# Moving eight score maxima out of the V projection, with one bias product per pair of tiles and products of zeros among ten maxima

**Profiler page.** The page is one execution under the profiler, slowest core; times in us unless marked ns, Lnnn a source line. Parts: engine busy times, 40 slices in busy tenths (PEclk is TensorE's granted clock), DMA queues, the critical chain, the costliest instruction groups (busy, mean ns, idle before and its releaser), DMA issues.

```text
span 1453.7 us, 24804 instructions
## 1 busy us (share of the span) xinstructions
PE 1345.2 (93%) x9528; PEld 816.8 (56%) x9528; DVE 1000.3 (69%) x1287; ACT 878.6 (60%) x1635; POOL 630.8 (43%) x1001
## 2 busy tenths in 40 slices
PE   6989999999999997589977999979999999999798
PEld 5977744444444446546656997743444444445698
DVE  6755479999999964375544644556999999992522
ACT  3446458888888863433225634315888888887442
POOL 3544337444444443511134515533856565565120
PEclk9899789999999998799998999876999999999999
DMA  7101445654556403000000003432433354531101
GB/s 269 5 1 55 157 122 118 146 112 96 114 113 126 89 25 104 1 0 1 0 0 30 1 1 119 149 83 56 101 94 101 95 122 111 117 88 34 41 16 44
DMA packets 77306, 111.13 MB, mean 76 GB/s; under 512 B 21589, under 2 KB 51031, under 8 KB 76791
## 3 DMA queue, kind: packets, MB, share of 16 engines
q0 software_dynamic: 31968, 51.42, 17.4%
q1 hardware_dynamic: 44500, 57.29, 12.2%
q10 hardware_dynamic: 720, 0.83, 0.2%
HBM read 77.09 MB, written 27.66 MB: 72 GB/s over the span
## 4 chain that ended last, share of the span: by engine, by line
PE 85%; DVE 5%; DMA 3%; ACT 3%; issue 2%; POOL 2%; SPq 0%; ACTq 0%; POOLq 0%; DVEq 0%
PE PS L979 23%; PE PS L1248 22%; PE PS L452 9%; PE PS L453 9%; PE PS L454 9%; PE PS L451 3%; PE PS L1522 2%; PE PS L1236 2%; PE PS L580 1%; PE PS L406 1%; PE PS L1564 1%; PE PS L996 1%; POOL hT_r L431 1%; PE PS L949 1%; DMA wA<-in_w_l 1%
## 5 line engine op out<-in xcount | busy, mean ns | idle before, releaser
L1200 DVE TENSOR_REDUCE nmx<-PS 128x1 f32<-128x1024 f32 x512 | 624.8, 1224 | 79.0 <-PE PS L979 64.0
L1299 ACT ACTIVATE arena<-PS 128x512 f32<-128x512 f32 x1024 | 556.2, 595 | 133.9 <-PE PS L1236 133.9
L979 PE MATMUL PS<-arena_r 49*128 49x512 f32 x1024 | 387.2, 459 | 12.6 <-DMA arena_r<-md 5.4
L1236 PE MATMUL PS<-arena_r 51*128 51x512 f32 x1024 | 383.0, 454 | 0.0
L1248 PE MATMUL PS<-arena,Vc 128*32 128x256 f32 x4096 | 349.2, 413 | 2.7
L979 PEld LDWEIGHTS PS<-arena_r 49*128 49x128 f32 x1024 | 162.4, 193 | 212.4 <-issue 188.9
L1248 PEld LDWEIGHTS PS<-arena,Vc 128*32 128x32 f32 x4096 | 114.6, 149 | 174.8 <-ACT arena L1299 138.8
L1236 PEld LDWEIGHTS PS<-arena_r 51*128 51x128 f32 x1024 | 159.0, 189 | 10.6 <-ACT arena L1299 9.1
L1112 POOL DMA_DIRECT2D arena_r<-pqk x256 | 129.0, 504 | 14.8 <-DMA pqk<-arena_r 7.8
L1114 POOL DMA_DIRECT2D arena_r<-pqk x256 | 126.1, 492 | 3.2 <-PE PS L1236 1.7
L431 POOL TENSOR_TENSOR hT_r<-hT,hT_r 128x512 fp32r<-128x512 f32 x48 | 62.4, 1305 | 127.0 <-ACT hT_r L423 126.1
(11 more groups left out here) (198 smaller groups left out, 2238.2 us busy)
## 6 DMA issues: line engine op xcount, KB each, us to landing
arena_r<-pqk POOLq DMA_DIRECT2D x256, 128.0 KB, 3.0
pqk<-arena_r SPq DMA_DIRECT2D x32, 512.0 KB, 3.9
arena_r<-pqk POOLq DMA_DIRECT2D x256, 64.0 KB, 3.1
od<-OE SPq DMA_DIRECT2D x64, 128.0 KB
Vc<-arena SPq DMA_DIRECT2D x64, 64.0 KB, 1.8
aux<-od SPq DMA_DIRECT2D x16, 256.0 KB
aux<-rd SPq DMA_DIRECT2D x16, 256.0 KB
X<-in_x SPq DMA_DIRECT2D x4, 512.0 KB, 6.9
```

The costliest lines, as they stand in the source:

```text
L979: last = nc.tensor.matmul(bank(max_bank(g) + half), QS_r[0:MAX_ROWS, s, t * P:(t + 1) * P], KS_r[0:MAX_ROWS, s, half * CW:(half + 1) * CW] ...
L1200: nc.vector.tensor_reduce(nmx[:, g // TT % 4, g % TT:g % TT + 1], bank2(max_bank(g)), AX.X, ALU.max, negate=True).then_inc(S["max_used"], 1)
L1236: nc.tensor.matmul(bank(b), KS_r[rows_, s, t * P:(t + 1) * P], QS_r[rows_, s, half * CW:(half + 1) * CW], start=True, stop=True).then_inc( ...
L1299: nc.scalar.activation(PT[:, u % 4, half * CW:(half + 1) * CW], bank(item % RING), ACT.Exp, scale=HEADS[L]["scale"]).then_inc(S["ring_used ...
```

**Starting point.**

| what | value |
|---|---|
| median of three runs | 1463.82 us |
| profiled execution, its own time | 1455.54 us |
| its span | 1453.7 us |
| mean granted TensorE clock | 0.939 |
| TensorE matmul busy | 1345.2 us, 93% of the span |
| VectorE busy | 1000.3 us, 69% |
| ScalarE busy | 878.6 us, 60% |
| GpSimd busy | 630.8 us, 43% |
| TensorE's share of the chain that ended last | 85% |
| granted clock in 150 to 160 us, 160 to 170, 180 to 190, 190 to 200, 200 to 210 (l1) | 1.00, 0.69, 0.79, 0.72, 0.76 |
| granted clock in 920 to 930 us, 930 to 940, 940 to 950, 950 to 960, 960 to 970, 970 to 980 (l3) | 1.00, 0.59, 0.50, 0.72, 1.00, 0.64 |

**Task.**

```python
# block l1
qkv = (h @ Wqkv.T + bqkv).reshape(B, N, num_heads, hd, 3)
energy = jnp.einsum('bhqd,bhkd->bhqk', q, k)
att = jax.nn.softmax(energy, axis=-1) / D ** 0.5
out = jnp.einsum('bhqk,bhkd->bhqd', att, v)
...
# block l3
q = _split_heads(h @ wq + bq); k = _split_heads(h @ wk + bk); v = _split_heads(h @ wv + bv)
q = _apply_rotary(q, sin, cos); k = _apply_rotary(k, sin, cos)
scores = jnp.einsum('bhqd,bhkd->bhqk', q, k) / np.sqrt(HD)
attn = jax.nn.softmax(scores, axis=-1)
out = jnp.einsum('bhqk,bhkd->bhqd', attn, v)
```

**Modification.** The V rows of the last two chunks run without a max between them. Both tiles of a pair get their bias from one product of 512 columns, which comes ahead of the other products instead of one of 256 columns behind each tile's. The last four pieces are each followed by a max as before, now maxima 0 to 3. The other ten (4 to 13) come after the pieces; three products of a bfloat16 view of the identity with zeros, 512 columns wide, into bank 1, follow each of them. EARLY, the number of the first max that has two pairs of banks to alternate between, goes from 12 to 4. The turn of the first head's maxima comes behind max 9 instead of behind a piece, with its GpSimd, ScalarE and DMA steps moved accordingly. The third head's stack for the maxima is loaded before these steps instead of after them.

```diff
-EARLY = 12
+EARLY = 4
...
+        def fill(pe, b, n):
+            for _ in range(n):
+                nc.tensor.matmul(bank(b).rearrange("p (a t) -> p a t", t=16), ident[:, 0:P // 2].bitcast(BF16),
+                                 zeros8[:, :].bitcast(BF16)[:, None, :].to_broadcast([P, CW // 16, 16]),
+                                 start=True, stop=True)
...
# pe_qkv, V rows of the last two chunks
                         pe_value_rows(pe, L, n)
-                        pe_max(pe, L, n - CT * (d - 1))
...
# pe_qkv, behind each of the last four pieces
                     if d == NC - 1:
-                        pe_max(pe, L, 2 * CT + j)
-                        if j == 1:
-                            pe_turn(pe, L, 0, 0)
+                        pe_max(pe, L, j)
...
# pe_value_rows
+            if q == 0:
+                i = HEADED.index(L)
+                nc.tensor.matmul(PS[:, 2 + p, :].rearrange("p (q d) -> p q d", q=2), sel_r[:, :],
+                                 vbias_r[:, i:i + 1, :].to_broadcast([33, 2, D]), start=True, stop=False)
             for k in range(CC):
-                product(dst, h_tile(SITE[L], k, n), qkv_w(L, 2, k), k == 0, False)
-            last = nc.tensor.matmul(dst, sel_r[:, :], vbias_r[:, HEADED.index(L)], start=False, stop=True)
+                last = product(dst, h_tile(SITE[L], k, n), qkv_w(L, 2, k), False, q == 1 and k == CC - 1)
...
# pool_qkv
                         if e == 2:
                             exp_stack(pool, L, 0)
+                        if e == 3:
+                            max_stack(pool, L, 2)
...
                     pool_low(pool, L, 2 * CC * (NC - 1) + j)
-                    if j == 0:
-                        split_max(pool, L, 0)
-                    if j == 1:
-                        max_row(pool, L, 0)
             else:
                 exp_stack(pool, L, 0)
-                split_max(pool, L, 0)
-                max_row(pool, L, 0)
+                max_stack(pool, L, 2)
+            split_max(pool, L, 0)
+            max_row(pool, L, 0)
...
# act_qkv
-                        if c == NC and j == 1:
-                            act_turned(act, L, 0)
...
# dve_qkv
-                if d == NC - 1:
-                    for g in range(2 * CT):
-                        dve_max(dve, L, g)
...
                     if d == NC - 1:
-                        dve_max(dve, L, 2 * CT + j)
+                        dve_max(dve, L, j)
...
# pe_heads
             pe.wait_ge(*at(PIECE_READ[L], L, NQK))
+            pe.wait_ge(*at("h", SITE[L], 2 * NC))
             for g in range(EARLY, LEAD):
                 pe_max(pe, L, g)
+                fill(pe, 1, 3)
+                if g == TT + 1:
+                    pe_turn(pe, L, 0, 0)
...
# act_heads, ahead of its loop
+            act_turned(act, L, 0)
...
# pool_heads
-            max_stack(pool, L, 2)
             exp_stack(pool, L, 1)
```

**Effect.** Change in run time: -1.5%.

The kernel after the change takes 1433.33 us (median of four runs, 1431.18 to 1448.17), against 1460.66 us before in the same comparison. The ratio of the recorded comparison is 0.9852 with a 95% interval of 0.981 to 0.9894: 1.5% faster (the two medians alone would give 0.9813). The profiled execution took 1435.28 us, 20.3 us less than that of before, and its mean granted clock is 0.964 instead of 0.939.

What follows compares the result with a forecast made beforehand. TensorE was taken to bound the kernel, its granted clock deciding how fast. About 9 us in l1 and up to 24 in l3 gave 33 at best, 1431 us; with a part held back, 1437 us, eight times in ten 1422 to 1457.

Steps and rivals of the forecast that it cites:

- The clock ahead of the ring and in it: Ring start: zeros hold full clock; l1's first five items take 6.4 us instead of 9.4, l3 gains 14 us.
- The V rows: Last eight V rows in l1, without maxima at full clock: 7.6 us instead of 22.0, 14.4 us less.
- The maxima that stand alone: Ahead of the ring: eight more maxima at VectorE's pace, 1224 ns each, cost about 10 us with a longer wait.
- The trade: V rows and last pieces against lone maxima in l1: the ring begins 6 us earlier; about the same in l3.
- the last pieces: Last pieces in l1, partly at half clock before: 1.5 us more saved.
- The third head's stack: Ring of l3: it waits 4.29 us for this stack, which is now loaded earlier.
- The other side: Clock falls before the ten maxima; they take 24 us instead of 12 per block; about 1468 us; slower: 0.09.
- The sum: Whole kernel: 33 us at best, giving 1431 us; a part held back for low stretches, so 1437 us.

Runs made afterwards that it cites:

- the kernel with the order alone: The kernel after without the zeros and with the third head's stack loaded where it was before; order and bias product remain: 1443.19 us, ratio 0.9934.

**Why the prediction was nearly right.**

The main cause of the measured outcome (1.5% faster, 1433.33 us against 1460.66) is TensorE's granted clock in the two passages from the projections to the ring of exponentials, above all at the start of the ring: there it is 1.00 now, where in l3 it was 0.50 until 1010 us. From the first of the last eight V rows to the turn of the fourth head's maxima, l1 took 64.4 us before and 58.1 after, l3 87.7 and 71.9: 22.1 us together, where the whole profiled execution fell by 20.3. Of the 22.1 us, 19.9 lie in the ring (3.3 in l1, 16.6 in l3, with the 4.29 us that it no longer waits for the third head's stack). Two parts of the change make it, the order and the zeros, and neither gives all of it alone. With the new order and the bias product only, without zeros and without the early stack, the kernel took 1443.2 us (1440.0 to 1447.6), a ratio of 0.9934 to the kernel before; with the zeros added to that and nothing else, 1433.2 us (1432.3 to 1433.5), a ratio of 0.9843. What the bias product gives by itself was not measured. In the old order with zeros behind all of these maxima but the four behind the pieces, and with the early stack, the ratio was 0.9924. With the zeros alone taken out of the kernel after it took 1442.5 us, and in its trace the clock of l1 was at 0.50 from about 183 us until past 220.

Point by point:

- **The clock ahead of the ring and in it.** The forecast was that the zeros would keep TensorE busy beside VectorE's maxima and hold the clock at 1.00 into the ring, which would give 3 us in l1 and 14 us in l3. The clock did hold, and the sizes were right. Up to the fourth head's turn the ring gave 3.3 us in l1 and 16.6 us in l3, the latter against a forecast of 18.3 with the wait for the third stack. Without the zeros TensorE paused 0.4 us in each 1.13 us among the maxima, and after five such pauses it was at half clock. The Trainium skill, "TensorE: Matmul & The Clock Gate", section "A second HAM failure mode: psum-queue depth-cycling", tells of a kernel whose TensorE idles briefly and often between groups of products and whose clock falls back for it. The trace without the zeros agrees, with pauses of 0.38 to 0.46 us. That the pauses are the reason is only in part borne out: in the V rows of l1 before the change the clock fell about 3 us behind a pause of 0.64 us, with one more of 0.1 us between, and stayed at 0.50 with TensorE busy throughout, and with products of zeros ahead of each of those maxima it was 1.00 although TensorE paused 0.17 or 0.41 us in every row.
- **The V rows.** The forecast was 7.6 us for eight rows at full clock instead of 22.0. In l1 it was 8.5. In l3 it was 13.9, against 23.25 before, and this is the step that failed by size: TensorE waited 3.21 us there for ScalarE to empty the PSUM banks of V, since ScalarE first had to finish copies that wait for VectorE's rotary work, and then a table load of 1.28 us; behind that wait the clock fell to 0.50 for some 7 us (930.2 to 936.8). Before the change the maxima between the rows gave ScalarE that time.
- **The maxima that stand alone.** The forecast was that VectorE would set their pace at 1.22 us and that eight more would cost about 10 us. They cost 11.9 us in l1 and 11.6 us in l3. The term was too small because three products of zeros take 0.75 us and the products of a max 0.66 us, so TensorE sets the pace at 1.41 us. Without the zeros the same piece of l1 was 1.9 us shorter.
- **The trade.** So what the V rows gain is nearly given back ahead of the ring: in l1 13.5 us against 11.9, in l3 9.4 us lie under the 11.6 us of the maxima. Only the last pieces (1.5 us in each block) and the clock in the ring are left. The forecast had the ring begin 6 us earlier in each block; counted from the first V row it began 3.0 us earlier in l1 and 0.8 us later in l3, so all that l3 gained is the ring.
- **The third head's stack.** The forecast gave its early load the whole 4.29 us wait of l3. That was wrong as a cause: with the load put back where it was, the kernel took 1433.2 us, the same. The new order alone puts ten maxima ahead of the ring, and the load, issued 4.4 us ahead of the ring, is there in time. In the old order, with nothing else changed, the early load gave 1451.2 us, ratio 0.9952 (0.9908 to 0.9996). In its trace the clock also came back some 20 us earlier; whether that belongs to the load or to the scatter told below is not shown.
- **The other side.** That the clock would fall anyway at the wait ahead of the ten maxima did not happen: that wait was 0.42 us in l1 and 0.85 us in l3, and the clock stood at 1.00 on both sides of it. One of the four executions took 1448.17 us at a mean clock of 0.953 instead of 0.964 to 0.968; it has no trace, so where its clock fell is not known.
- **The sum.** Forecast 33 us at best and 1437 us as likeliest; 1433.33 us measured, 27 us under the median before and 22.1 us between the two traces. l1 gave 6.3 us instead of 9, l3 15.8 instead of up to 24. So the transitions gave 22 of the 33 us. That 1433.33 us still lies close to 1437 is in part luck: 6 us were held back, and the trace before, from which the terms were taken, was itself an execution of 1455.54 us, 8 us under the 1463.82 us that the forecast starts from.

Maxima among V rows need not bring the clock down: with products of zeros ahead of each of them in the old order, the V rows of l1 stood at 1.00 from 170 us on, where they had been at 0.50. Bare, they ran at 0.50 in all three traces of the old order.

What stays open is why the clock comes back when it does. Two kernels with the same maxima in l1 (after without zeros, with the third stack early or late) fell at the same place and returned some 24 us apart (at about 203 and 227 us), though their medians agree. This fits the wide spread of the executions of a kernel whose clock falls: nearly all of the kernel before lie between 1446 and 1476 us (one took 2380.65 us, unexplained), and those without zeros between 1435.9 us (mean clock 0.955) and 1450.6 us (0.943), against 1432.3 to 1433.5 us for the kernel after with the stack put back. Open too is what in the maxima brings the clock down, the pauses beside them or the products themselves.

**What to carry to other kernels.**

Where another engine paces TensorE for a few microseconds, look at the granted clock behind that stretch, not only at the idle time in it: maxima with pauses of 0.4 us between them, which cost nothing by themselves, were followed here by 20 to 44 us at half clock. Harmless products in the pauses can be worth more than they cost: here 1.9 us in l1 against 9 us of the whole kernel. Three of them took longer than the pause, which made TensorE the slower engine; whether two would hold the clock no run shows. When a kernel's clock falls, its executions spread by 15 us and more, so compare medians, and take one trace for one execution. And a move that clears one stretch should be summed with the stretch that receives the work: here the V rows gave 13.5 us in l1 and the maxima took 11.9 back.

**What the runs showed of the hardware that was not expected.**

- A TensorE that is fully busy can stay at 1.2 GHz for long. With the zeros taken out, l1 was at 0.50 from 190 to 220 us with 10.00 of 10.00 us busy in the last two thirds of it. In the kernel with the order alone it was back within 200 to 210 us.
- The clock can fall with hardly a pause. In l1 before the change a pause of 0.64 us and one of 0.1 us stood ahead of the fall at about 164 us, and TensorE was busy 10.00 of 10.00 us at 0.50 behind it.
- Products whose moving data is all zeros count for the clock: it stayed at 1.00 through fourteen microseconds of maxima with three such products of 512 columns (0.75 us) behind each, and fell without them.
